# GpSimd scales three of the ten rows of each unit of the second layer's features in place of ScalarE

**Profiler page.** The page is one execution under the profiler, slowest core; times in us unless marked ns, Lnnn a source line. Parts: engine busy times, 40 slices in busy tenths (PEclk is TensorE's granted clock), DMA queues, the critical chain, the costliest instruction groups (busy, mean ns, idle before and its releaser), DMA issues.

```text
span 2445.3 us, 55376 instructions
## 1 busy us (share of the span) xinstructions
PE 1825.2 (75%) x11222; PEld 1453.6 (59%) x11223; DVE 1929.5 (79%) x4725; ACT 763.2 (31%) x1324; POOL 1733.9 (71%) x1799
## 2 busy tenths in 40 slices
PE   3787777776677777777777777767667677989998
PEld 2366665565555555555555555555555556878776
DVE  9899899898888788888788888878888978444443
ACT  5000112222323333334444444444545456000000
POOL 4777777777777777777777777777777750677762
PEclk9888899989988889888988889888999887999999
DMA  5233334444444444444444544454545436877772
GB/s 162 42 81 100 96 98 107 119 109 118 122 116 125 124 117 125 123 125 128 129 130 128 139 134 126 134 148 132 141 136 139 134 102 241 311 256 253 243 264 84
DMA packets 173543, 345.00 MB, mean 141 GB/s; under 512 B 73112, under 2 KB 127233, under 8 KB 159286
## 3 DMA queue, kind: packets, MB, share of 16 engines
q1 hardware_dynamic: 34016, 153.05, 20.8%
q0 software_dynamic: 61008, 99.84, 16.6%
q10 hardware_dynamic: 78278, 89.92, 10.9%
HBM read 247.95 MB, written 94.68 MB: 140 GB/s over the span
## 4 chain that ended last, share of the span: by engine, by line
POOL 55%; issue 22%; SPq 8%; PE 7%; DVE 3%; DMA 3%; ACT 2%; DVEq 0%; POOLq 0%; ACTq 0%
POOL rows_buf L624 46%; SPq L469 5%; POOL nodes_buf L624 5%; POOL features_buf L624 4%; DMA rows_buf<-table,hots 2%; PE ps L910 2%; PE ps L710 2%; SPq L392 1%; PE ps L826 1%; PE ps L697 1%; DVE zone L1446 1%; PE ps L727 1%; ACT features_buf L986 1%; SPq L513 0%; SPq L393 0%
## 5 line engine op out<-in xcount | busy, mean ns | idle before, releaser
L624 POOL DMA_INDIRECT rows_buf<-table,hots x1539 | 1493.3, 970 | 478.6 <-issue 463.8
L826 PE MATMUL ps<-zone,planes 128*128 128x400 f16 x2352 | 599.9, 378 | 380.9 <-DVE zone L1446 257.8
L1446 DVE TENSOR_SCALAR zone<-iota_c,planes 128x400 f16<-128x400 int16 x2352 | 658.2, 332 | 80.6 <-issue 57.6
L1047 ACT ACTIVATE features_buf<-ps 128x800 f16<-128x800 f32 x392 | 328.1, 837 | 1218.3 <-PE ps L826 1213.5
L826 PEld LDWEIGHTS ps<-zone,planes 128*128 128x128 f16 x2352 | 248.1, 105 | 567.4 <-issue 508.2
L710 PE MATMUL ps<-wet,zone 128*128 128x96 f32 x3136 | 434.1, 293 | 148.0 <-DVE features_buf L1409 91.9
L710 PEld LDWEIGHTS ps<-wet,zone 128*128 128x128 f32 x3136 | 404.7, 204 | 204.8 <-DVE features_buf L1409 126.1
L697 PEld LDWEIGHTS ps<-hots,features_buf 128*96 128x96 f32 x3120 | 464.2, 192 | 36.8 <-issue 22.0
L697 PE MATMUL ps<-hots,features_buf 128*96 128x128 f32 x3120 | 482.1, 306 | 0.0
L1195 DVE TENSOR_TENSOR planes<-ps,planes 128x1536 f16<-128x1536 f32 x196 | 341.4, 1742 | 0.0
L1050 ACT ACTIVATE ps<-zeros 128x800 f32<-128x800 f32 x392 | 330.0, 842 | 12.5
(11 more groups left out here) (194 smaller groups left out, 1045.2 us busy)
## 6 DMA issues: line engine op xcount, KB each, us to landing
counts<-features_buf ACTq DMA_DIRECT2D x392, 200.0 KB
zone<-edge_t SPq DMA_DIRECT2D x98, 768.0 KB
single<-table SPq DMA_DIRECT2D x3072, 0.4 KB
rows_buf<-counts SPq DMA_DIRECT2D x18, 1600.0 KB
rows_buf<-table,hots POOLq DMA_INDIRECT x1539
planes<-counts SPq DMA_DIRECT2D x9, 1600.0 KB
hots<-counts SPq DMA_DIRECT2D x9, 1600.0 KB, 7.0
table<-planes SPq DMA_DIRECT2D x5, 840.0 KB
```

The source lines that it names most:

```text
L624: nc.gpsimd.indirect_dma_start(out=into[:, t, :], out_offset=None, in_=table, in_offset=bass.IndirectOffsetOnAxis(ap=at[:, t:t + 1], axis= ...
L826: nc.tensor.matmul(count_ps[:, bass.ds(banks[k], WC)], row_hot[:, u % 2, g * GS + k, :], pair_hot[:, g * GS + k, :], start=False, stop=Fal ...
L1047: nc.scalar.activation(count_out[:, k], bank, ACT.Copy, accum_out=row_sum[:, bass.ds(p, 1)]).then_inc(moved, 1)
L1446: last = nc.vector.tensor_scalar(pair_hot[:, k, :], iota_c[:, :], step_pair[:, bass.ds(i * (IS * SC) + (u * SC + k), 1)], None, ALU.is_equal)
```

**Starting point.**

| | before |
|---|---|
| median of 3 runs | 2441.85 us (2438.69 to 2449.98) |
| profiled execution: time | 2447.09 us |
| profiled execution: span | 2445.3 us |
| busy: TensorE / VectorE | 1825.2 us (75%) / 1929.5 us (79%) |
| busy: ScalarE / GpSimd | 763.2 us (31%) / 1733.9 us (71%) |
| DMA | 345.00 MB, 141 GB/s over the span |

**Task.**

```python
def _layernorm(x, axis=-1, eps=1e-05):
    m = jnp.mean(x, axis=axis, keepdims=True)
    v = jnp.var(x, axis=axis, keepdims=True)
    return (x - m) / jnp.sqrt(v + eps)

def _L1_gnn_ref(feat, src, dst, W, b):
    m = jax.nn.relu(feat[src]) + EPS
    logits = BETA * m
    seg_max = jax.ops.segment_max(logits, dst, num_segments=N)
    ex = jnp.exp(logits - seg_max[dst])
    denom = jax.ops.segment_sum(ex, dst, num_segments=N)
    a = ex / denom[dst]
    msg = jax.ops.segment_sum(a * m, dst, num_segments=N)
    feats = feat + msg
    return feats @ W + b

h = jnp.maximum(_layernorm(x, axis=-1), 0.0)
x = x + _L0_gnn_ref(h, edge_index, edge_attr_96, ...)
h = jnp.maximum(_layernorm(x, axis=-1), 0.0)
x = x + _L1_gnn_ref(h, src, dst, L1_gnn_W, L1_gnn_b)
```

**Modification.** For rows 7, 8 and 9 of each unit of the second layer's features, ScalarE's activation is replaced by GpSimd's `tensor_scalar` (multiply and add, one instruction a row), and one `tensor_scalar` over the three rows takes the maximum with zero. Those who read the features wait for the second signal too. GpSimd's queue has these instructions between the last gather of the first layer and the branch of the second. The first layer's features were already split in that way, between ScalarE and VectorE. Since the new signal takes a semaphore, two semaphores of the softmax's chain on VectorE are merged: the reciprocal now waits also for the `scalar_tensor_tensor` ahead of it.

```diff
@@ -286,6 +286,7 @@
         scaled = sem("scaled")
         features = sem("features")
         more_features = sem("more_features")
+        rest_scaled = sem("rest_scaled")
         bias_row = sem("bias_row")
         bias_added = sem("bias_added")
         table_out = sem("table_out")
@@ -376,7 +377,7 @@
         block_ps = sem("block_ps")
         soft_done = sem("soft_done")
         soft_turned = sem("soft_turned")
-        soft_step = [sem(f"soft_step{k}") for k in range(5)]
+        soft_step = [sem(f"soft_step{k}") for k in range(4)]
         soft_added = sem("soft_added")
         ones_ready = sem("ones_ready")
         residual_out = sem("residual_out")
@@ -556,6 +557,7 @@
 
                 def own_store(u):
                     sp.wait_ge(features, NU + u + 1)
+                    sp.wait_ge(more_features, NU + u + 1)
                     for part in (slice(0, EVEN), slice(EVEN, NP)):
                         sp.dma_start(own_rows.rearrange("(p j) d -> p j d", j=NJ)[part, units[u], :],
                                      hs[part, units[u], :]).then_inc(own_out, 16)
@@ -645,6 +647,15 @@
                 chunk_rows(0, u)
             chunk_rows(0, NC - 1, tiles=T_END)
 
+            for u in range(NU):
+                pool.wait_ge(scaled, NU + u + 1)
+                for j in range(u * UN + AU, (u + 1) * UN):
+                    nc.gpsimd.tensor_scalar(hs[:, j, :], xs[:, j, :], inverse[:, j:j + 1], shift[:, j:j + 1],
+                                            ALU.mult, ALU.add).then_inc(rest_scaled, 1)
+                rest = hs[:, u * UN + AU:(u + 1) * UN, :]
+                pool.wait_ge(rest_scaled, (u + 1) * (UN - AU))
+                nc.gpsimd.tensor_scalar(rest, rest, 0.0, None, ALU.max).then_inc(more_features, 1)
+
             with pool.If(fast_of(pool) < 1):
                 pool.wait_ge(step_done, SC + NSTEP)
                 nc.gpsimd.memset(zone[D:P, NS * CE:NB * P], 1.0).then_inc(ones_ready, 1)
@@ -680,8 +691,8 @@
                 for g in range(NG):
 
                     pe.wait_ge(features, layer * NU + g * JG // UN + 1)
-                    if layer == 0 and (g + 1) * JG % UN == 0:
-                        pe.wait_ge(more_features, g * JG // UN + 1)
+                    if (g + 1) * JG % UN == 0:
+                        pe.wait_ge(more_features, layer * NU + g * JG // UN + 1)
                     if g >= 2:
                         pe.wait_ge(turned_out, layer * NG + g - 1)
                     for k in range(JG):
@@ -982,7 +993,7 @@
 
             def feature(layer, u):
                 act.wait_ge(scaled, layer * NU + u + 1)
-                for j in range(u * UN, u * UN + (AU, UN)[layer]):
+                for j in range(u * UN, u * UN + AU):
                     last = nc.scalar.activation(hs[:, j, :], xs[:, j, :], ACT.Relu, scale=inverse[:, j:j + 1],
                                                 bias=shift[:, j:j + 1])
                 last.then_inc(features, 1)
@@ -1072,6 +1083,7 @@
             with act.If(flag > 0):
                 def exp_of(u):
                     act.wait_ge(features, NU + u + 1)
+                    act.wait_ge(more_features, NU + u + 1)
                     if u >= NE:
                         act.wait_ge(weighted_ready, u - NE + 1)
                         wait_high(act, u - NE)
@@ -1604,15 +1616,14 @@
                     nc.vector.tensor_scalar(soft[:, slot, 2, 0:D], weight, 0.5, None, ALU.max
                                             ).then_inc(soft_step[2], 1)
                     nc.vector.scalar_tensor_tensor(total, weight, MSG_EPS * P_SCALE, total, ALU.mult, ALU.add
-                                                   ).then_inc(soft_step[3], 1)
-                    dve.wait_ge(soft_step[2], b + 1)
-                    nc.vector.reciprocal(soft[:, slot, 2, D:2 * D], soft[:, slot, 2, 0:D]).then_inc(soft_step[4], 1)
-                    dve.wait_ge(soft_step[3], b + 1)
-                    dve.wait_ge(soft_step[4], 2 * b + 1)
+                                                   ).then_inc(soft_step[2], 1)
+                    dve.wait_ge(soft_step[2], 2 * b + 2)
+                    nc.vector.reciprocal(soft[:, slot, 2, D:2 * D], soft[:, slot, 2, 0:D]).then_inc(soft_step[3], 1)
+                    dve.wait_ge(soft_step[3], 2 * b + 1)
                     nc.vector.scalar_tensor_tensor(soft[:, slot, 3, 0:D], total, 1.0 / P_SCALE,
                                                    soft[:, slot, 2, D:2 * D], ALU.mult, ALU.mult
-                                                   ).then_inc(soft_step[4], 1)
-                    dve.wait_ge(soft_step[4], 2 * b + 2)
+                                                   ).then_inc(soft_step[3], 1)
+                    dve.wait_ge(soft_step[3], 2 * b + 2)
                     dve.wait_ge(residual_in[u % BU], (i + (u // BU + 1)) * 32)
                     nc.vector.tensor_tensor(soft[:, slot, 3, 0:D], soft[:, slot, 3, 0:D], own[:, u % BU, :], ALU.add
                                             ).then_inc(soft_done, 1)
@@ -1662,6 +1673,7 @@
                     for into, group in turned_group(h1t[0:D, 0:N], g):
                         last = nc.vector.tensor_copy(into, group)
                     last.then_inc(turned_out, 1)
+                dve.wait_ge(more_features, 2 * NU)
                 for half in range(2):
                     if half:
                         dve.wait_ge(stage_out, 16)
```

**Predicted.** Bound between the layers: a ScalarE and VectorE chain to the table's last store and GpSimd's first second-layer gather, then the gathers. About 1.9 us moved forward, half given back, summed to 1 us less: 2441 us, between 2435 and 2449.

**Effect.** Run time went up by 0.82%.

| | before | after |
|---|---|---|
| median of 6 runs each | 2443.25 us (2438.69 to 2449.98) | 2464.28 us (2460.17 to 2468.84) |
| ratio, 95% interval | | 1.0082 (1.0062 to 1.0101) |
| span of the profiled execution | 2445.3 us | 2460.7 us |

The changed kernel is 0.8% or 21 us slower. No run of the one overlaps with a run of the other.

The account below looks back on a forecast made before the run.

Parts of the forecast that it names:

- the 45 us between the layers: Stretch between first and second layer, out of 2445 us, in which alone the change was taken to act.
- ScalarE's saving: Second layer's features: three rows fewer on ScalarE save 1.1 us a unit, at most 2.2 us on the chain.
- The gain behind it: Table's last store issues and landing, behind VectorE: expected to give back half, leaving about 1 us gained.
- VectorE's 1.9 us: Between the layers: VectorE's idle waits of 1.09 and some 0.8 us, by which its last product could move forward.
- GpSimd's price: GpSimd's added rows and maximum between the layers: 1.5 to 2.5 us a unit, done before ScalarE's exponential needs them.
- The rival named: GpSimd's rows slow or blocking VectorE, last unit and gathers 5 to 10 us late: about 2450 us; no own chance given.
- The merged wait in the softmax: VectorE's softmax in the second layer: about 0.1 us more a block, counting only for the last block.

Follow-up runs that it names:

- numbers_kept: The changed kernel with its new semaphore declared last, so every other semaphore keeps its old place; all instructions as in the change: 2462.36 us, ratio 1.0069.
- by_tensor_tensor: The changed kernel with GpSimd's three rows a unit scaled and shifted by tensor_tensor, a sum with zeros replacing the maximum: 2441.14 us, ratio 0.9999.

**Why the prediction was wrong.**

The forecast was 2441 us, a gain of 1 us, within 2435 to 2449. The kernel took 2464.28 us against 2443.25, a ratio of 1.0082 (1.0062 to 1.0101).

**The main cause of the outcome.** Each indirect gather on GpSimd takes 11 ns more: 955 ns at the median in place of 944, the minimum 951 in place of 940. The first layer has 1,539 of them in a row and is paced by them; they took 1512.7 us in place of 1493.3, and the layer's end comes 18 us later. That is nearly all of the 21 us; the second layer's 245 gathers took 11 ns more as well, an estimated 2.7 us. It comes with GpSimd's `tensor_scalar` instructions, but not from their running ahead of the gathers in the same execution: the gathers are slower from the first one on, while the first of the new instructions runs 43 us after the last of the first layer's, and in a variant whose GpSimd program is bit for bit the old one up to there, the gathers still took 956 ns. With the rows scaled and shifted by `tensor_tensor` on GpSimd (the maximum with zero left out), and all waits and ScalarE's share as in the change, the gathers were back at 944 ns and the kernel at 2441.14 us (0.9999, 0.9981 to 1.0017). With the maximum put back as `tensor_scalar`, so that only the multiply-and-adds are replaced, they stayed at 944 ns, and the kernel took 2446.38 us (1.0013, 0.9999 to 1.0027). In these two variants the programs of the other four engines are those of the change, byte for byte.

**What was ruled out, and what stays open.** Each of these alone left the gathers at 944 or 945 ns and the time within 0.13% of before: the new and merged semaphores; one `tensor_scalar` at the start; a second load of GpSimd's library; 22 instructions more in its program; one late multiply-and-add on 13 columns; and the five maxima by `tensor_scalar` with the rest by `tensor_tensor`. With the rows of two units only (six multiply-and-adds over 125x96 and two maxima) the loss was whole: 955 ns and 2463.21 us. Which property counts stays open: the kernels with the longer gathers have six or fifteen multiply-and-adds over whole rows, and eight or twenty `tensor_scalar` in all, while the others have no multiply-and-add wider than 13 columns, and five `tensor_scalar` at most. It may be the kind of operation, its width or the number. Why these make another instruction's work longer by 11 ns was not shown. A cost that comes with any multiply-and-add behind a second library load does not fit the runs: the kernel with one late multiply-and-add had the same kind of instruction behind such a load, and its gathers stayed at 944 ns. Two other causes were not tested: where the program's parts lie in memory (only its length was varied), and a state that an earlier execution of the same program leaves behind, as its new instructions did run before the next execution's gathers.

**The step that failed: that the change acts only in the 45 us between the layers.** The forecast took the first layer, 2,000 us of gathers, as unchanged; no instruction of it was touched. No term of the sum and no rival had a price for the gathers. They carried 46% of the chain that ended last, so 1.2% on each of them outweighs anything that could happen between the layers. The range of the forecast had no room for that.

**ScalarE's saving was right, and so was VectorE's.** Three rows fewer were to save 1.1 us a unit: 2.6 us in place of 3.7. VectorE's last product was to move forward by about 1.9 us; counted from the first product with the second weight matrix, it ended after 44.9 us in place of 46.6, so 1.7 us.

**The gain behind it was mis-sized.** Half of VectorE's 1.9 us was to come through the table's stores; nothing did. From that same product to the second layer's first gather it was 57.9 us in place of 57.1. All kernels with the old features code had 55.2 to 57.5 us there and all with the new 56.4 to 58.0, so no gain shows. Two things stood behind VectorE. The chain that ended last ran through SyncE's issues of the stores for 11.9 us, in place of 5.3 us, and the last issue on it was out only 0.6 us earlier. That VectorE ended 1.7 us sooner could no longer count in full. Then its landing took 8.28 us in place of 6.92, on DMA engines that were 92 to 98% busy in the last 45 us.

**GpSimd's price was right for the first four units, and too low for the last.** It was estimated at 1.5 to 2.5 us a unit. Each of the first four units took about 1.22 + 0.94 = 2.2 us. The last took 5.96 + 1.70 = 7.7 us, while VectorE ran products of two operands in SBUF beside it: 1.99 us a row in place of 0.41. The slowing shows on GpSimd's side alone: VectorE's products were hardly longer, 1.15 to 1.27 us in place of 1.16. It cost nothing here: the rows were ready 4.3 us ahead of ScalarE's exponential.

**The rival named was the wrong one.** It was that GpSimd's rows come late and hold up the last unit, for about 2450 us. The rows did get slow, and held up nobody; nor did they block VectorE's two-input products, of which none took over 1.27 us beside them.

**The merged wait in the softmax** was to cost 0.1 us for the last block at most. The semaphores and that wait alone gave 2442.97 us (0.9998, 0.9983 to 1.0013): no cost shows, though that interval could not show one so small. In its trace, at the median of the second layer's blocks, the `reciprocal` begins 0.12 us later behind the `scalar_tensor_tensor` ahead of it (0.29 us in place of 0.17), but the next one follows after 1.07 us in all in place of 1.02, so 0.05 us a block.

**What to carry to other kernels.**

If an engine runs a long series of one instruction that paces the kernel, compare the median and the minimum of that instruction before and after any change to the same engine's program, even one that runs much later. Mark the last event ahead of the changed code and see whether it has moved; here it had, by 18 us, so the loss was not where the change is. The idle engine was not free to use here: 8 short instructions on GpSimd cost 1,539 others 11 ns each, and the same arithmetic with its products and sums in another instruction form did not. And time saved on an engine need not arrive: here a queue of store issues and DMA engines over 90% busy stood behind it.

**What the runs showed of the hardware that was not expected.**

- The duration of GpSimd's indirect gather, 128 rows of 96 f32, has two levels between programs: minimum/median 940/944 ns or 951/955 ns. It holds for all of a program's gathers, also those of wider rows (946 or 957 ns), and three programs had the upper level, the other ones seen the lower. All three have six or fifteen GpSimd `tensor_scalar` with scale and shift per partition over whole rows of 125x96, and eight or twenty `tensor_scalar` in all; the other eight have five at most. Each level was read from one traced execution of a kernel, and the times measured for that kernel go with it.
- The level does not depend on GpSimd's instructions up to the gather: identical words ran at 944 ns (the kernel before) and at 956 ns (`numbers_kept`).
- The fill of 32x4096 f32 on GpSimd did not follow these levels: it took 3506 ns in the kernel before and in the changed one, and the iota of 128x2352 took 2087 ns in both.
- GpSimd's `tensor_scalar` over 125x96 f32 took 0.41 us a row in the first four units and 1.99 us in the last, beside VectorE's `scalar_tensor_tensor` on SBUF operands. `tensor_tensor` over 125x288 took 0.67 to 0.85 us on average of the five units (`by_tensor_tensor`).
